# A software-pipelined convolution block on one core: the loop over units written out on every engine

### Which function is being tuned?

```python
gx = gn(x).reshape(8 * 32, 16, 128, 128)            # group norm, no weights
gap, gmp = gx.mean((2, 3)), gx.max((2, 3))
channel_weight = sigmoid(norm(conv1x1([gap, gmp])))  # norm over the 1 x 1 pixel
x_h, x_w = gx.mean(3), gx.mean(2)
xh, xw = split(conv1x1([x_h, x_w]))                  # w_s1
sx = gx * sigmoid(conv1x1(xh)) * sigmoid(conv1x1(xw))
sx = conv3x3(sx, w_s3) + b_s3                        # 16 -> 16 channels
spatial_weight = sigmoid(norm(sx))                   # norm over the 128 x 128 pixels
out = x + gx * channel_weight * spatial_weight
```

### Which lines change?

The hardware loop goes. All steps from -5 to 128 are written out in the same order, on all five engines; `t` is a Python integer everywhere, so semaphore targets and addresses become constants. `PER`, which was equal to `XS` = 6, is dropped. Work, order, buffers and semaphores are as they were.

```diff
@@ -27,7 +27,6 @@
 ROW_TILE = P // 2
 W_LOADS = 3
-PER = XS
 LATE = BANKS + 1 + 2 * RB
@@ -171,14 +170,8 @@
         def turns(eng, body):
 
-            first, last = 1, (UNITS - 4) // PER
-            for t in range(1 - XS, first * PER):
-                body(t, t % PER, t // PER)
-            with eng.Fori(first, last) as turn:
-                for q in range(PER):
-                    body(turn * PER + q, q, turn)
-            for t in range(last * PER, UNITS + 1):
-                body(t, t % PER, t // PER)
+            for t in range(1 - XS, UNITS + 1):
+                body(t, t % XS, t // XS)
```

### Where does the old version spend its time?

One profiled execution on the slowest core, in us unless ns is written; L12 is line 12 of the kernel. 1 busy time (PEld: TensorE's weight loads), 2 busy tenths in 40 slices (PEclk: granted clock), 3 DMA queues, 4 the chain that ended last, 5 costly groups with the idle time before them and its releaser, 6 DMA issues.

```text
span 3524.7 us, 138640 instructions
## 1 busy us (share of the span) xinstructions
PE 3343.9 (95%) x52244; PEld 1601.2 (45%) x52244; DVE 3421.2 (97%) x1997; ACT 2968.4 (84%) x6274; POOL 1993.6 (57%) x907
## 2 busy tenths in 40 slices
PE   2999999999999999999999999999999999999996
PEld 1444444444444444444444444444444444444443
DVE  8899999999999999999999999999999999999995
ACT  2888888888888888888888888888888888888886
POOL 2566555655555565555566556556555655665562
PEclk9999999999999999999999999999999999999998
DMA  5466666666666667666666666666666666666654
GB/s 127 114 149 159 162 161 154 163 165 151 160 165 158 156 163 166 150 160 166 155 158 164 163 151 163 164 153 160 165 159 153 163 165 151 160 164 159 158 133 97
DMA packets 1115266, 547.03 MB, mean 155 GB/s; under 512 B 65712, under 2 KB 1114544, under 8 KB 1114544
## 3 DMA queue, kind: packets, MB, share of 16 engines
q1 hardware_dynamic: 836016, 403.05, 51.1%
q10 hardware_dynamic: 278528, 134.28, 13.8%
HBM read 268.63 MB, written 268.44 MB: 152 GB/s over the span
## 4 chain that ended last, share of the span: by engine, by line
DVE 33%; PE 29%; issue 22%; SPq 4%; ACT 3%; ACTq 3%; POOL 2%; DMA 2%; DVEq 0%; POOLq 0%
PE conv_ps L712 24%; DVE mx L624 8%; DVE sp_buf L579 7%; DVE sums L609 7%; DVE gated L664 4%; PE pos_ps L712 4%; SPq L240 4%; DVE fold L597 3%; ACTq L350 2%; DMA out<-sp_buf 2%; DVE sp_buf L589 2%; ACT sp_buf L361 2%; POOL rstd L301 1%; PE cw_ps L712 1%; POOL rstd L268 1%
## 5 line engine op out<-in xcount | busy, mean ns | idle before, releaser
L712 PE MATMUL conv_ps<-gated,W_conv 64*32 64x512 f32 x49152 | 2828.8, 593 | 56.4 <-ACT sp_buf L361 37.5
L712 PEld LDWEIGHTS conv_ps<-gated,W_conv 64*32 64x32 f32 x49152 | 1145.3, 106 | 1551.8 <-issue 1503.3
L287 POOL TENSOR_TENSOR gated<-gate_w,gate_hr 128x2048 f32<-128x2048 f32 x256 | 1175.1, 4590 | 20.2 <-POOL gate_hr L276 17.4
L361 ACT ACTIVATE sp_buf<-conv_ps,weights 128x512 f32<-128x512 f32 x1024 | 692.5, 677 | 207.5 <-DMA out<-sp_buf 120.4
L268 POOL TENSOR_TENSOR rstd<-var_e,consts 128x1 f32<-128x1 f32 x256 | 302.1, 1180 | 932.1 <-ACT var_e L398 932.1
L579 DVE SCALAR_TENSOR_TENSOR sp_buf<-xt,negm,sp_buf 128x2048 f32<-128x2048 f32 x256 | 600.3, 2345 | 30.1 <-ACT sp_buf L415 30.1
L589 DVE SCALAR_TENSOR_TENSOR sp_buf<-sp_buf,kfac,xt 128x2048 f32<-128x2048 f32 x256 | 602.1, 2352 | 9.0
L664 DVE SCALAR_TENSOR_TENSOR gated<-xt,negm,gated 128x2048 f32<-128x2048 f32 x256 | 591.2, 2351 | 14.2 <-POOL gated L287 14.2
L609 DVE TENSOR_REDUCE sums<-xt 128x32 f32<-128x4096 f32 x128 | 564.7, 4412 | 0.0
L624 DVE TENSOR_REDUCE mx<-xt 128x2 f32<-128x4096 f32 x128 | 564.3, 4408 | 0.0
L301 POOL TENSOR_TENSOR rstd<-var_e,consts 128x4 f32<-128x4 f32 x129 | 369.4, 2864 | 335.9 <-DVE var_e L651 335.9
(11 more groups left out here) (80 smaller groups left out, 1704.7 us busy)
## 6 DMA issues: line engine op xcount, KB each, us to landing
out<-sp_buf SPq DMA_DIRECT2D x2048, 128.0 KB, 2.5
xt<-in_x SPq DMA_DIRECT2D x1024, 128.0 KB, 3.4
xt<-in_x ACTq DMA_DIRECT2D x1024, 128.0 KB, 3.5
weights<-in_by_channel SPq DMA_DIRECT2D x1, 116.5 KB, 2.1
S_chan<-in_same_channel SPq DMA_DIRECT2D x1, 64.0 KB, 1.9
masks<-in_row_masks SPq DMA_DIRECT2D x1, 12.0 KB, 1.7
```

The costliest lines, as they stand in the source:

```text
L287: nc.gpsimd.tensor_tensor(gated[:, d, j, 1:1 + NB, 1:1 + W], gate_w[:, d, j].unsqueeze(1).to_broadcast([P, NB, W]), gate_hr[:, d, j].unsqu ...
L361: nc.scalar.activation(sp_buf[:, g, k * BB:(k + 1) * BB], conv_ps[:, k], ACT.Identity, bias=V["b_s3"], accum_out=sums2).then_inc(evac, 1)
L712: return nc.tensor.matmul(ps, lhsT, rhs, start=start, stop=stop)
```

### How fast was the old version?

| | |
|---|---|
| time, median of 3 | 3525.88 us (3524.71 to 3526.2) |
| profiled execution | 3526.81 us, its span 3524.7 us |
| instructions | 138640 |
| busy share of the span | PE 95%, DVE 97%, ACT 84%, POOL 57% |
| DMA | 547.03 MB, mean 155 GB/s |
| mean granted TensorE clock | 0.989 |

### What did the forecast say?

VectorE, busy for 97% of the span, was taken to bound the kernel. Steps 5 to 124 at 26.67 us each would save 12.1 us: 3525.9 - 12.1 = 3513.8 us, predicted as 3514 us, between 3510 and 3521.

### What happened to the run time?

The edit hardly moved the run time (-0.29%).

| | before | after |
|---|---|---|
| median | 3525.78 us (3524.71 to 3527.52, 8 runs) | 3516.09 us (3513.28 to 3516.61, 8 runs) |
| span of the profiled execution | 3524.7 us | 3514.3 us |
| instructions | 138640 | 125538 |
| code fetched (two instruction queues) | 7.57 + 2.13 MB | 6.90 + 1.12 MB |

The time fell by 9.7 us. The ratio is 0.9971, with a 95% interval of 0.9960 to 0.9982.

What follows compares the result with a forecast made beforehand.

Steps and rivals of the forecast that it cites:

- The size and the sign: Whole kernel: 3514 us, between 3510 and 3521; chance 0.84 of faster by over 0.2%, 0.11 within 0.2%, 0.05 slower.
- VectorE bounds the kernel: All steps: VectorE, busy 97% of the span, sets each step's length; TensorE, at 95%, should not take the gain back.
- The step that went wrong in its naming: End of each of 19 turns: branch and register arithmetic go; a turn loses some 0.6 us, half in its first step.
- Code fetch: Loop body: nothing new to pay, as 7.57 MB through one queue meant the body was already fetched again every turn.
- The sum: Steps 5 to 124: 119 steps take 3186.34 us, at 26.67 us each 3174.2 us, so 12.1 us less.
- The way to slower: Written-out steps: straight code stalls an engine more often; all 114 at 27.01 us would give 3553 us; slower: chance 0.05.

### Why was the prediction right?

**The size and the sign.** Forecast was 3514 us, in a range of 3510 to 3521, with a chance of 0.84 of faster by over 0.2%. The kernel takes 3516.09 us, 9.7 us less than before (ratio 0.9971, 0.9960 to 0.9982), so the time forecast was 2.1 us too low.

**VectorE bounds the kernel.** The prediction said that a step lasts as long as VectorE's stream needs and that TensorE, close behind, would not take the gain back. This held. With the hardware loop put back on VectorE alone the kernel took 3525.41 us, the time of the kernel before. With the loop on the four other engines and VectorE written out it took 3517.65 us. With the loop on TensorE alone it took 3516.18 us, though TensorE then stood idle for 2.2 to 2.8 us at the top of a turn.

**The main cause.** It is register arithmetic that can't hide. In the loop's first step VectorE computed the targets of its next waits behind the wait for its row sums, where no long pass was running: five register instructions, 0.32 us, in each of 19 turns. That is 6.1 us, the largest part of the 11.2 us that the turns gave. With those targets computed before the row sums, and everything still looped, the kernel took 3516.80 us against 3526.84, and the step fell from 27.01 to 26.69 us. The rest of a turn's 0.59 us is one such instruction in the second step (0.07 us), 0.1 us in the third step, whose cause was not isolated, and about 0.015 us in every looped step, in which a register instruction stands behind the small product after the maxima (the next pass starts 0.107 us behind that product in place of 0.093).

**The step that went wrong in its naming.** The prediction put the loss down to the branch at the end of a turn together with the register arithmetic, without telling them apart. With six steps in a turn the branch costs VectorE no time that shows: the next instruction comes 0.26 us behind it, under a pass that is still running, the row sums start 2.27 us behind that pass's start, in the loop as in written-out code, and the 0.3 us is there in the first turn of a loop too, which no branch leads into. The sum didn't need the two apart, as both go with the loop; that it came out is no evidence for the branch's part.

**Code fetch.** The prediction held that it would cost nothing new, because every turn fetched its body again: it spread the 7.57 MB of one queue over the instructions of all engines. But that queue moved 7.57 MB in each kernel with TensorE looped in turns of six steps and 6.90 MB in each with TensorE written out, whatever VectorE did, so it says nothing of VectorE. For VectorE the premise was wrong: with VectorE alone looped the other queue moved 0.96 MB, less than the 1.12 MB with all engines written out. With twelve steps in VectorE's turn it moved 1.30 MB, and VectorE stood idle for 0.8 to 1.6 us at each return. The total code fetched did fall with the change, from 9.70 to 8.02 MB. The straight code does pay a little: three steps of about 27.0 us, 41 steps apart, 1.0 us in all.

**The sum.** The prediction took 12.1 us off between steps 5 and 124, read off one profile; 11.4 us came. The 19 turns gave 19 x (160.62 - 160.03) = 11.2 us. The profile of before also held about 1.2 us of stretches in its first two turns (160.85 and 161.60 us; the first is there with VectorE alone looped too), which the forecast counted as the loop's, and the kernel after has the 1.0 us of its three long steps. Another 1.0 us of the span's difference was lost outside these steps: 0.28 us before step 5 and 0.72 us behind step 124. From step 124 on the code is the same in all the kernels, and that stretch took 117.6 to 118.1 us in the three profiles with VectorE written out and 116.2 to 117.4 us in the five with VectorE looped. With one profile of each kernel it stays open whether this part belongs to the change.

**The way to slower.** It was that straight code stalls an engine more often than the few written-out steps showed, at worst to 3553 us. It came about in three steps of the 114 that the change wrote out, which cost 1.0 us together.

### What carries over to other kernels?

Where one engine has almost no gaps, take the distance between the same instruction in successive steps: it is steady to about 0.01 us here and shows a loss of 0.3 us in 27 that no busy share shows. In a hardware loop, look at what register arithmetic stands between a wait that drains the engine and the next instruction; computing those targets under the long pass before gave a ratio of 0.9976 (0.9966 to 0.9985) here, where writing out the loop gave 0.9971 (0.9960 to 0.9982); the intervals overlap. A longer loop body was no halfway house to straight code here: twice the steps in a turn more than halved the returns (8 in place of 18) and made each dearer by more than it saved.

### What did the runs show of the hardware?

- One register instruction of VectorE with nothing to hide it stretches the step by 0.06 to 0.09 us: 0.09 us for one ahead of the totals, 0.23 us for four (in place of two plain waits) ahead of the channel maxima, 0.07 us for one in the second step of a turn.
- VectorE's return to the top of its loop cost nothing visible with 178 instructions in the loop (the next instruction came 0.26 us behind the branch, under a running pass), and left the engine idle for 0.8 to 1.6 us with 347 (the next instruction came 2.7 to 3.5 us behind the branch). The first turn, entered from straight code, had no such stall.
- TensorE stood idle for 2.2 to 2.9 us at each of its 18 returns to the top of a loop of six steps, and made it up in the steps behind. In the kernel before, behind the turn that VectorE's long step of 27.01 us belongs to, TensorE's step took 25.66 us (the same small product at 1062.46 and 1088.12 us) while VectorE's took 26.7 us, so it made up about 1 us in a step.
